# Steps of the first shared expert unit for batches 0 and 1, placed beside the last batch's attention

### Which function is being tuned?

```
x = x + tanh(g_ffn) * ffn(layernorm(x))
# in ffn, after rms norm: causal attention of 16 heads of 32, added to x; then
h      = rms(x, w_ln2)                       # 2048 rows
probs  = softmax(h @ w_router);  top 2 of 8 experts of width 352
sh     = silu(h @ w_sh_gate) * (h @ w_sh_up) @ w_sh_down      # width 1408
sh     = sh * sigmoid(h @ w_sh_eg)
x      = x + routed + sh
```

### What does the change do?

The fillers go away. In their place TensorE runs the six gate and up steps of batches 0 and 1 of the first shared unit, and their eight down products, cut in 72 pieces of three matmuls: four pieces in each quad from the second on, one ahead of each turn, and 12 more between the three ending steps of the last block. The expert stage leaves these steps out. The pieces use the banks `HT0` and `HT1`, so the last round's turns use one bank (`PB`) instead of two. The tanh, gating, rounding and rest of each step join the queues of ScalarE, VectorE and GpSimd in that round; the splits of the unit's weights move from the middle of the round to its beginning. The operands take buffers of attention weights and of `rope` that are free by then. Batches 0 and 1 are loaded again later for the second unit; batch 2 is loaded in the ending. The rows that the products are added to (`xs`) are split in an early and a late buffer, each loaded ahead of the use, where before all were loaded behind the split rows of batches 1 to 3. The gate of the early rows (`sg`) is computed at the beginning of the round.

```diff
         steps = [(u, b, c) for u in range(NSB) for b in range(B) for c in range(parts(u))]
+        SE = EARLY * NCH
+        def piece_quad(n):
+            return 1 + n // HG, n % HG
+        def gate_end(s):
+            return piece_quad(8 * s + 3 + (12 if s > NCH else 0))
+        def up_end(s):
+            return piece_quad(8 * s + 7 + (12 if s > NCH else 0))
+        def down_end(m):
+            return piece_quad(32 + 3 * m + 2)
...
         def turned_bank(b, v):
-            return (PB, HT0)[v % 2] if b == B - 1 else PB
+            return PB
...
                         load_gate_up(0, c, NE)
                     for c in range(NCH):
                         load_down(0, c, NE)
-                    sp.wait_ge(qk_done, 2 * T4 * B)
+                    sp.wait_ge(hh_st, 32 * T4 * EARLY)
                     sp.wait_ge(v_mm, T4 * B)
-                    for j, part in enumerate((hah0, hal0)):
-                        sp.dma_start(part[:].bitcast(f32), hhd[j, 0]).then_inc(hh_ld[0], 16)
+                    for j, part in enumerate((rows_hi[0], rows_lo[0])):
+                        sp.dma_start(part.bitcast(f32), hhd[j, 0]).then_inc(hh_ld[0], 16)
+                    sp.wait_ge(qk_mm, 2 * T4 * B)
+                    for j, part in enumerate((rows_hi[1], rows_lo[1])):
+                        sp.dma_start(part.bitcast(f32), hhd[j, 1]).then_inc(hh_ld[1], 16)
+                    for i in range(T4):
+                        sp.wait_ge(x2_st[i], 16 * EARLY)
+                    for e in range(EARLY):
+                        sp.dma_start(xs_rows(T4 * e, T4 * e + T4), x2d[e]).then_inc(xs_ld, 16)
...
                 rows_out(B - 1, T4 - 1, step)
+                if step == 0:
+                    sp.wait_ge(gu_mm, SE)
+                    sp.wait_ge(hh_st, 32 * T4 * (EARLY + 1))
+                    for part, src in ((hah[EARLY], hhd[0, EARLY]), (hal[EARLY], hhd[1, EARLY])):
+                        sp.dma_start(part[:].bitcast(f32), src).then_inc(hh_ld[EARLY], 16)
             def moe_stage():
                 attention_ended(sp)
-                for b in range(1, B):
+                sp.wait_ge(gu_mm, SE)
+                sp.wait_ge(d_acc, T4 * EARLY)
+                for b in list(range(EARLY + 1, B)) + list(range(EARLY)):
                     for j, part in enumerate((hah[b], hal[b])):
                         sp.dma_start(part[:].bitcast(f32), hhd[j, b]).then_inc(hh_ld[b], 16)
-                for b in range(B):
-                    sp.dma_start(xs[:, T4 * b:T4 * b + T4, :], x2d[b]).then_inc(xs_ld, 16)
+                    if b == EARLY + 1:
+                        for e in range(EARLY, B):
+                            sp.dma_start(xs_rows(T4 * e, T4 * e + T4), x2d[e]).then_inc(xs_ld, 16)
...
                 pe.wait_ge(ex_done, UN * b + v + 1)
-                if v > (b == B - 1):
-                    pe.wait_ge(pt_done, UN * b + v - (b == B - 1))
+                if v:
+                    pe.wait_ge(pt_done, UN * b + v)
                 for kb in range(i + 1):
                     mm = nc.tensor.transpose(turned_bank(b, v)[:, kb * P:(kb + 1) * P],
                                              EX[:, a, kb * P:(kb + 1) * P], ident[:])
...
-            def keep_warm(n):
-                for _ in range(n):
-                    nc.tensor.matmul(HT1.rearrange("p (a t) -> p a t", a=T4), identb[:],
-                                     maskb[:].unsqueeze(1).broadcast_to([P, T4, P]), start=True, stop=True)
...
+            def shared_pieces():
+                def gate_wait(j):
+                    pe.wait_ge(wgh_s, j + 1)
+                    gate_up_split(pe, 0, j)
+                def product(into, parts, rhs_parts, n, wait=lambda k: None):
+                    for k in range(n):
+                        wait(k)
+                        for j, (a, c) in enumerate(((0, 0), (0, 1), (1, 0))):
+                            mm = nc.tensor.matmul(into, parts[a](k), rhs_parts[c](k),
+                                                  start=(k == 0 and j == 0), stop=(k == n - 1 and j == 2))
+                        if k < n - 1:
+                            yield
+                    return mm
+                def gate_up(e, c):
+                    s = NCH * e + c
+                    if c == 0:
+                        pe.wait_ge(hh_ld[e], 32)
+                    if s == 0:
+                        pe.wait_ge(y_z, T4 * B)
+                    elif s == NCH + 1:
+                        pe.wait_ge(d_acc, T4 - 1)
+                    else:
+                        pe.wait_ge(f_p, s)
+                    rows = [lambda j, w=w: w[:, j, :] for w in (rows_hi[e], rows_lo[e])]
+                    mm = yield from product(HT0, [lambda j, w=w: w[:, j, c * P:(c + 1) * P] for w in (wgh[0], wgl[0])],
+                                            rows, KC, *([] if s else [gate_wait]))
+                    mm.then_inc(early_g, 1)
+                    yield
+                    if s == NCH + 1:
+                        pe.wait_ge(d_acc, T4)
+                    elif s:
+                        pe.wait_ge(f_a, s)
+                    mm = yield from product(HT1, [lambda j, w=w: w[:, j, EW + c * P:EW + (c + 1) * P]
+                                                  for w in (wgh[0], wgl[0])], rows, KC)
+                    mm.then_inc(gu_mm, 1)
+                    yield
+                def down(e, tt):
+                    m = T4 * e + tt
+                    if m == 0:
+                        pe.wait_ge(wdh_s, NCH)
+                        down_split(pe, 0, 1)
+                        down_split(pe, 0, 2)
+                    if tt == 0:
+                        pe.wait_ge(f_ah, NCH * (e + 1))
+                        pe.wait_ge(f_al, NCH * (e + 1))
+                    if tt < 2:
+                        pe.wait_ge((f_p, f_a)[tt], (NCH + 1, SE)[e])
+                    else:
+                        pe.wait_ge(d_acc, m - 1)
+                    mm = yield from product((HT0, HT1)[tt % 2],
+                                            [lambda c, w=w: w[c][:, tt * P:(tt + 1) * P] for w in (early_hi[e], early_lo[e])],
+                                            [lambda c, w=w: w[:, c, :] for w in (wdh[0], wdl[0])], NCH)
+                    mm.then_inc(d_mm, 1)
+                    yield
+                for c in range(NCH):
+                    yield from gate_up(0, c)
+                yield from gate_up(1, 0)
+                for tt in range(T4):
+                    yield from down(0, tt)
+                for c in range(1, NCH):
+                    yield from gate_up(1, c)
+                for tt in range(T4):
+                    yield from down(1, tt)
             def round_(b, s):
...
                     scores(b, 0)
                 for q in range(NQ):
                     i, m = quad(q)
-                    if s == B:
-                        if q == 0:
-                            pe.wait_ge(y_z, T4 * B)
-                        keep_warm(1)
                     if att and q + 1 < NQ:
                         scores(b, q + 1)
-                    if s == B:
-                        keep_warm(2)
                     for a in range(HG):
+                        if s == B and q:
+                            next(shared)
                         if att:
                             turn(b, HG * q + a)
-                        if s == B:
-                            keep_warm(1)
                         if scn and q:
...
+            shared = shared_pieces()
...
             for step in range(3):
                 finish(B - 1, T4 - 1, step)
+                for _ in range((6, 3, 3)[step]):
+                    next(shared)
...
-                s = 0
+                s = SE
                 for u in range(NSB):
-                    for b in range(B):
+                    for b in range(0 if u else EARLY, B):
                         for c in range(parts(u)):
                             shared_gate_up(s)
-                            if s == 5:
+                            if s == SE + 5:
                                 ranks()
                             s += 1
-                        if b:
+                        if b > (0 if u else EARLY):
                             shared_down(u, b - 1)
...
+            def early_tanh(n):
+                act.wait_ge(early_g, n + 1)
+                if n == 0:
+                    act.wait_ge(qk_done, 2 * T4 * B)
+                if n:
+                    act.wait_ge(f_a, n)
+                nc.scalar.activation(early_ft, HT0, ACT.Tanh, scale=0.5).then_inc(f_t, 1)
+            def early_round(n):
+                act.wait_ge(f_a, n + 1)
+                if n == 0:
+                    act.wait_ge(qk_mm, 2 * T4 * B)
+                e, c = divmod(n, NCH)
+                if e:
+                    act.wait_ge(x2_st[c], 16 * (B - 1))
+                    act.wait_ge(lg_done, T4 * (B - 1))
+                nc.scalar.activation(early_hi[e][c], early_fa, ACT.Copy).then_inc(f_ah, 1)
...
```

(161 more changed lines are left out.)

### What does the profiler show before the change?

One profiled execution on the slowest core, in us unless ns is written; L12 is line 12 of the kernel. 1 busy time (PEld: TensorE's weight loads), 2 busy tenths in 40 slices (PEclk: granted clock), 3 DMA queues, 4 the chain that ended last, 5 costly groups with the idle time before them and its releaser, 6 DMA issues.

```text
span 1926.8 us, 26809 instructions
## 1 busy us (share of the span) xinstructions
PE 1553.0 (81%) x9216; PEld 1185.3 (62%) x9216; DVE 1179.3 (61%) x1730; ACT 887.9 (46%) x1973; POOL 809.6 (42%) x809
## 2 busy tenths in 40 slices
PE   5246877777967778777769787899999999999995
PEld 2234544555645555545547455778788899999973
DVE  4689658887578886589863343333332566656545
ACT  4443446664356663566641573121211466666510
POOL 0595135552256541366532121144321455655544
PEclk8555986888967898968888997999999999999997
DMA  5620001210101110001101112722120577777464
GB/s 196 234 77 22 23 6 33 61 45 28 40 22 50 50 39 29 11 28 55 45 23 66 56 40 80 314 83 93 50 71 1 197 251 252 250 249 261 153 236 158
DMA packets 92374, 191.56 MB, mean 99 GB/s; under 512 B 8704, under 2 KB 25600, under 8 KB 88912
## 3 DMA queue, kind: packets, MB, share of 16 engines
q1 hardware_dynamic: 87120, 173.07, 26.0%
q0 software_dynamic: 5120, 16.78, 2.6%
HBM read 136.21 MB, written 53.61 MB: 99 GB/s over the span
## 4 chain that ended last, share of the span: by engine, by line
PE 42%; DVE 5%; issue 5%; ACT 3%; POOL 3%; DMA 0%; DVEq 0%; ACTq 0%; SPq 0%; POOLq 0%
PE scores L528 21%; PE bank L528 12%; POOL yab L1947 2%; PE scores L647 1%; PE bank L675 1%; PE bank L592 1%; DVE YA L1396 1%; ACT EX L1051 1%; PE bank L839 1%; PE bank L660 1%; DVE HS L1386 1%; PE bank L702 1%; ACT PT L1059 1%; DVE nm L1438 1%; ACT bank L1016 1%
## 5 line engine op out<-in xcount | busy, mean ns | idle before, releaser
L1796 POOL TENSOR_TENSOR GB<-DU,BB 128x512 f32<-128x512 f32 x256 | 326.8, 1289 | 127.1 <-DVE HS L1386 68.1
L592 PE MATMUL bank<-ident,HS 128*128 128x128 f32 x896 | 185.3, 343 | 173.0 <-DVE YA L1396 118.6
L1386 DVE TENSOR_TENSOR_SCAN HS<-bank,GB 128x512 f32<-128x512 f32 x224 | 273.7, 1222 | 48.4 <-ACT bank L1016 23.9
L592 PEld LDWEIGHTS bank<-ident,HS 128*128 128x128 f32 x896 | 125.1, 172 | 222.7 <-DVE YA L1396 157.8
L1016 ACT ACTIVATE bank<-DL,aneg 128x512 f32<-128x512 f32 x224 | 154.9, 692 | 132.1 <-DVE HS L1386 130.8
L1396 DVE SCALAR_TENSOR_TENSOR YA<-bank,Ct,YA 128x512 f32<-128x512 f32 x224 | 165.0, 737 | 28.4 <-PE bank L592 26.3
L1059 ACT ACTIVATE PT<-bank 128x128 f32<-128x128 f32 (+3 forms) x256 | 110.8, 433 | 113.8 <-PE bank L660 112.5
L528 PE MATMUL scores<-xth,wgh 128*128 128x256 f32 x552 | 158.1, 286 | 2.1 <-DVE fa L1682 1.2
L528 PE MATMUL scores<-xth,wgl 128*128 128x256 f32 x552 | 156.1, 283 | 0.0
L528 PE MATMUL scores<-xtl,wgh 128*128 128x256 f32 x552 | 156.1, 283 | 0.0
L660 PE MATMUL bank<-ident,EX 128*128 128x128 f32 x640 | 129.5, 303 | 24.6 <-ACT PT L1059 23.3
(11 more groups left out here) (245 smaller groups left out, 3849.0 us busy)
## 6 DMA issues: line engine op xcount, KB each, us to landing
wgr<-wffn_in SPq DMA_DIRECT2D x108, 384.0 KB, 6.3
wdr<-wffn_in SPq DMA_DIRECT2D x81, 256.0 KB, 3.4
BB<-b_scratch SPq DMA_DIRECT2D x64, 256.0 KB, 3.2
xg<-V SPq DMA_DIRECT2D x1, 11776.0 KB, 38.8
xr<-xg SPq DMA_DIRECT2D x23, 512.0 KB, 5.7
yg<-ysb SPq DMA_DIRECT2D x23, 512.0 KB, 6.2
hah<-hhd SPq DMA_DIRECT2D x5, 1024.0 KB, 5.9
hal<-hhd SPq DMA_DIRECT2D x5, 1024.0 KB, 8.0
```

What stands on the lines that cost most here:

```text
L592: mm = nc.tensor.transpose(state_bank(s, q)[:, et * P:(et + 1) * P], HS[:, n % 2, et, tt * P:(tt + 1) * P], ident[:])
L1386: nc.vector.tensor_tensor_scan(HS[:, n % 2, et, :], decay_bank(s, k), GB[:, k % 4, :], 0.0, ALU.mult, ALU.add).then_inc(scan_done, 1)
L1796: nc.gpsimd.tensor_tensor(GB[:, k % 4, :], DU[:, et, :], BB[:, n % 2, :], ALU.mult).then_inc(gb_ready, 1)
```

### How fast was the old version?

| | before |
|---|---|
| median of 3 runs (lowest to highest) | 1927.52 us (1926.82 to 1930.18) |
| time of the profiled execution | 1928.64 us |
| span of its profile | 1926.8 us |
| TensorE matmul busy (PE) | 1553.0 us, 81% |
| VectorE busy (DVE) | 1179.3 us, 61% |
| ScalarE busy (ACT) | 887.9 us, 46% |
| GpSimd busy (POOL) | 809.6 us, 42% |
| mean granted TensorE clock | 0.863 of full speed |

### What did the forecast say?

TensorE was taken to bound the kernel before and after. The terms -48 - 6 + 15 + 3 + 4 + 2 gave -30 us; with 3 us kept back, the forecast was 1900 us, between 1885 and 1916.

### Did it help?

Run time went down by 1.6%.

The changed kernel takes 1898.46 us (median of 4 runs, 1897.27 to 1900.39) against 1927.17 us before (4 runs). The ratio is 0.984, with a 95% interval from 0.9828 to 0.9853. The forecast was 1900 us. The profiled executions are 31.4 us apart and the medians 28.7, as the changed kernel's profile is of its fastest execution.

The account below looks back on a forecast made before the run.

Parts of the forecast that it names:

- The removal: Expert stage: 6 steps of 24 and 8 down products of 9, 216 matmuls at 0.223 us, leave: 48 us less.
- the late load of `xs`: Expert stage: the first down add waits for this load, 8.0 us in two waits; loading earlier gains 6 us.
- The quads: Attention quads: 15 us for more matmuls, 3 for the last copy, 4 for longer queues.
- The term for the last copy: Quads, ahead of the product with V: the 17.6 us wait stays and no filler runs beside it, 3 us more.
- The other two terms of the quads: Quads: 68 more matmuls at 0.223 us, 15 us more; longer in-order queues of ScalarE and VectorE, 4 us more, an estimate.
- a piece of three matmuls covers the copy: Quads, single bank: each turn waits 0.44 us for the previous turn's copy; a piece of 0.67 us in between should cover it.
- The fillers' place in the sum: Quads: 60 pieces, 180 matmuls, replace 112 fillers of the same 512 columns; 68 x 0.223 = 15 us more.
- The ending: Last block's ending: 12 pieces (8 us) fit in idle time but for about 2 us; the 0.65 clock may rise.
- The 3 us kept back for the second unit's weights: Second shared unit: its weights are needed sooner behind the same loads; 3 us held back from the 30 us gain.
- The feared case: Quads: new chain on single buffers holds each of 16, 56 us more instead of 22, about 1934 us; chance of slower 0.03.

### Why was the prediction right in its sum and wrong in two of its terms?

The main cause of the gain is as predicted: 216 matmuls of 128x512 left a stretch that TensorE bounds (it was busy for 103.0 of 111.0 us there) and went beside the attention, where TensorE ran fillers and waited for other engines. Leaving them out altogether, with nothing put in, made the kernel 45.3 us faster (1884.33 us against 1929.6); doing them beside the attention costs 14.4 of these again (1898.7 us). The measured gain of the change is 28.7 us (1927.17 to 1898.46), the forecast was 27. The place was cheap for two reasons: 180 of the matmuls stand where 112 fillers ran, and TensorE's idle time in the quads fell by 7.5 us (from 22.0 of 116.7 us to 14.5 of 130.3). The fillers' going is no gain by itself: with them taken out of the kernel before, and nothing put in, it took 1935.04 us.

Point by point:

- The removal, forecast at 216 x 0.223 = 48 us, was right. In the expert stage 144 such matmuls run in 32.64 us in both traces, 0.227 each, which makes 49.0 us; the stage up to the second unit is 49.9 us shorter (111.0 to 61.1). That the stage runs without a gap was not so: TensorE stood idle for 8.0 of the 111.0 us, in the waits of the next point.
- The step that the late load of `xs` (the rows that the products are added to) holds TensorE, and that 6 us of its 8.0 us of waits come back with an earlier load, failed. The rows had landed at least 15 us before the add in the kernel before (1226.5 against 1242.28 us) and 32 us before it in the changed one. The waits are VectorE's: its in-order queue has other work ahead of the add. In the kernel before, the chain that ranks and counts the routed rows stands ahead of one add (5.6 us of wait) and two splits of the next unit's weights ahead of another (2.4 us). The change moved the chain behind the unit's last step, so both stand ahead of one add, and the wait is 9.8 us, longer by 1.8. Two operations of the chain also took 2.5 us more than in the kernel before, beside work of GpSimd (the last section has them). With the chain two steps earlier, and no load moved, the wait fell to 2.4 us, those of the splits, and the kernel by 8.1 us. The trace before could have shown it: the add starts at 1242.28 us, in the moment that the chain's last cast is through. The name of the add's tile said nothing of what it had waited for.
- The quads were forecast to grow by 22 us (15 for 68 more matmuls, 3 for the last copy, 4 for longer queues) and grew by 13.6. The term for the last copy had the wrong sign. TensorE's wait ahead of the product with V, for ScalarE's last copy, was to stay at 17.6 us and lose the cover of a filler, 3 us more; it fell to 8.4 instead. With one bank for the turns TensorE waits for copies at two places, 8.4 us there and 2.5 at the turns, 10.9 us in all against 18.1 over the same quads before, so 7.2 us less instead of 3 more. The place of the wait goes with the banks: ahead of the product with V it is 18.1 us with two banks and fillers, 25.8 with two and no fillers, and 8.4 with one, whether each piece has three matmuls or one. Its sum goes with the work between: 28.5 us without fillers (25.8 and 2.7), 24.2 with one matmul in each piece (8.4 and 15.8), 10.9 with three. That ScalarE's weight splits left the quads as well, 5.2 us of its time, may have a share in it; that wasn't tried apart.
- The other two terms of the quads, 15 us for the matmuls and 4 for the queues, were about right together: 13.6 and 7.2 make 20.8 against 19. But it was more TensorE time and not longer queues: its busy time grew by 21.1 us (94.74 to 115.80). A part of that is the clock at the beginning, which the sum left out. The first quad has neither fillers nor pieces, its clock is half of full speed (0.50 over 10.4 us, against 0.67 before), and the second quad's first two pieces took 1.39 and 1.28 us where later ones take 0.70. From product with V to product with V the second quad took 7.7 us against 4.4, 3.2 of the 13.6 us.
- That a piece of three matmuls covers the copy that a single bank makes each turn wait for was right: 2.5 us of waits in all. With one matmul in each piece it was 15.8 us.
- The fillers' place in the sum was right in size and thin in reason. They were counted as TensorE time that the pieces replace, 112 for 180. The clock goes with them too: without them it is 0.79 in the quads against 0.96, and the kernel takes 0.23% more. The pieces took that task over, at 0.95. With a third of their matmuls the clock is 0.82, and the quads take 132.4 us for 120 matmuls less, against 130.3. The Trainium skill, "TensorE: Matmul & The Clock Gate", Part 1, says that activity releases the throttle and that the throttled state is the default, which idleness brings back; these four traces agree with it.
- The ending, forecast at +2 us, was right: 19.0 to 21.2 us (the 23.6 us that it was read from took in 3.8 us of the expert stage). The clock there rose from 0.67 to 0.84, as the prediction held possible. What that gives the expert stage was not in the sum: its first 144 matmuls took 32.94 us against 35.05, at a clock of 1.00 instead of 0.94. It goes with how busy TensorE was in the ending: 35.08 us behind the old ending (9.7 us busy of 19.0) with the 216 matmuls left out, 35.42 behind one with a third of the pieces' matmuls (11.2 of 19.8), 32.94 behind this one (17.8 of 21.2).
- Not in the sum either: 3.1 us ahead of the quads. The gate of the early rows and the low parts of the first unit's weights (1.8 and 2.9 us) now stand in VectorE's queue ahead of the last rotated keys, and the first scores come at 1065.6 us instead of 1062.5. It is no difference between executions, as about 40 us earlier both traces are at the same matmul within 0.1 us (1024.43 and 1024.32). No run tried it apart.
- The 3 us kept back for the second unit's weights were not needed: all that lies behind the first unit takes 617.2 us against 617.6.

That the sum came out so near is luck in part. The 8 us lost on the load of `xs` (1.8 more instead of 6 less) and the 8 us gained in the quads (13.6 for 22) cancel, and the 3.1 us ahead of the quads stand where 3 us had been kept back for something else. The feared case, a chain of tanh, gating, rounding and rest that holds every quad for 3.5 us more, did not come: ahead of the pieces TensorE has 0.6 us of idle time in all, and none of it ends with those engines.

### What carries over to other kernels?

Work put into a stage where the engine waits can cost less than its own time: count the wait that the trace shows ahead of the next dependent step, and expect part of it to be filled. Fillers can be exchanged for real work of the same kind, but price both sides with the clock, as less work can take the same time (here 132.4 us for 120 matmuls less, against 130.3), and look at the stretch that is left without either. Before a wait is put down to a load, look up when the load landed, and look at the queue of the engine that ends the wait: if that engine was busy up to the instruction, its order is the cause. Here moving a chain by two steps was worth 8 us.

### What did the runs show of the hardware?

The granted clock differed with the large matmuls that TensorE had between the small ones. In stretches of 117 to 132 us of the same attention work it was 0.96 with seven 128x512 fillers a quad, 0.95 with twelve such matmuls from the second quad on, 0.82 with four, and 0.79 with none. The 0.95 is an average of two levels: 0.50 up to the first of these matmuls, at 1076 us, and 1.00 from 1081 us to the end of the quads.

Two VectorE operations with two SBUF inputs took 1.33 and 1.77 us in place of 0.29 while GpSimd ran one of its own. GpSimd's row of that moment in the changed kernel, and VectorE's (start us, us):

```profile
1255.55 3.62 POOL L2117 TENSOR_TENSOR wgl<-wgr,wgh 128x768 fp32r<-128x768 f32 x2 [1.29 <-ACT wgh L1352]
```

```profile
1255.85 0.29 DVE L1827 TENSOR_TENSOR pr<-pr,bank 128x128 f32<-128x128 f32 x1
1256.17 1.33 DVE L1828 TENSOR_TENSOR pr<-pr,nt 128x128 f32<-128x128 f32 x1
1257.54 1.77 DVE L1831 TENSOR_TENSOR oh<-oh,pr 128x128 f32<-128x128 f32 x1
1259.35 0.28 DVE L1832 TENSOR_REDUCE i8f<-oh 128x16 f32<-128x128 f32 x1
1259.67 0.29 DVE L1831 TENSOR_TENSOR oh<-oh,pr 128x128 f32<-128x128 f32 x1
```

GpSimd's two operations end at 1259.17 us. The same 128x128 form (L1831) takes 1.77 us beside them and 0.29 us at 1259.67, behind them. L1828, with two SBUF inputs as well, takes 1.33 us; L1827, which has one input in a bank, takes 0.29 us beside them. With the routing's chain two steps earlier, where GpSimd is idle, L1828 and L1831 take 0.29 us each. The Trainium skill, "SBUF — State Buffer", section "Who interferes with whom", says that VectorE's second SBUF input comes through a read interface shared with GpSimd, so that an instruction with two such inputs contends with a GpSimd instruction that reads SBUF, and that one with at most one doesn't, outside VectorE's 2-port modes. The trace agrees, L1827 and L1828 side by side above all.
